# In the layer pipeline, the norm's apply and its multiplies move to the fourth item, and GpSimd's root behind the unit's first mask

**Trace summary.** The page is one execution under the profiler, slowest core; times in us unless marked ns, Lnnn a source line. Parts: engine busy times, 40 slices in busy tenths (PEclk is TensorE's granted clock), DMA queues, the critical chain, the costliest instruction groups (busy, mean ns, idle before and its releaser), DMA issues.

```text
span 5330.8 us, 114063 instructions
## 1 busy us (share of the span) xinstructions
PE 4408.5 (83%) x43126; PEld 2610.7 (49%) x43126; DVE 3292.6 (62%) x14115; ACT 2603.4 (49%) x5100; POOL 1823.8 (34%) x3734
## 2 busy tenths in 40 slices
PE   3779999999999999984669999788770069999999
PEld 3634555555555555543633446455540034446777
DVE  3177777777777777754047772399899957772111
ACT  0336777777777777761324553444440024553333
POOL 3055666666666666662223221000000022220000
PEclk9879999999999999995768998888885568997999
DMA  3600000000000000001511000100100000000000
GB/s 95 163 11 4 2 12 2 2 12 2 6 8 2 12 2 6 2 2 30 165 29 41 1 1 1 25 13 13 31 17 17 0 12 1 1 1 3 5 5 7
DMA packets 125108, 101.75 MB, mean 19 GB/s; under 512 B 22384, under 2 KB 103568, under 8 KB 124560
## 3 DMA queue, kind: packets, MB, share of 16 engines
q1 hardware_dynamic: 119952, 85.00, 5.8%
q0 software_dynamic: 4608, 9.45, 0.8%
HBM read 74.56 MB, written 19.86 MB: 18 GB/s over the span
## 4 chain that ended last, share of the span: by engine, by line
PE 58%; DVE 19%; ACT 7%; POOL 7%; issue 5%; another core or an unknown queue 1%; DMA 1%; SPq 0%; POOLq 0%; DVEq 0%; ACTq 0%; PEldq 0%
PE ps L1746 6%; PE ps L1738 6%; PE ps L1317 5%; PE ps L1357 5%; PE ps L1302 4%; PE ps L1502 4%; PE ps L1514 4%; PE ps L1278 3%; PE ps L1288 3%; PE ps L1543 2%; PE ps L1187 2%; ACT arena L1928 2%; ACT arena L1910 2%; PE ps L1231 2%; DVE arena L2824 2%
## 5 line engine op out<-in xcount | busy, mean ns | idle before, releaser
L2294 DVE CUSTOM_DVE_ANT_0 arena<-ps,mask_win 128x256 f32<-128x256 f32 (+1 forms) x3072 | 1009.3, 387 | 258.5 <-PE ps L1302 256.7
L1910 ACT ACTIVATE arena<-ps 128x512 f32<-128x512 f32 (+1 forms) x1536 | 752.0, 543 | 567.6 <-PE ps L1317 558.5
L1317 PE MATMUL ps<-arena 32*64 32x384 f32 (+2 forms) x6144 | 743.8, 478 | 74.2 <-ACT arena L1910 73.8
L1302 PE MATMUL ps<-arena 32*64 32x192 f32 (+2 forms) x12288 | 696.6, 324 | 14.4 <-DVE arena L2294 13.8
L1746 PEld LDWEIGHTS ps<-w,arena 128*128 128x128 f32 x4096 | 545.1, 195 | 266.3 <-issue 223.4
L2174 ACT ACTIVATE arena<-ps,eb 128x512 f32<-128x512 f32 x512 | 352.2, 689 | 547.0 <-PE ps L1738 546.9
L2467 DVE CUSTOM_DVE_ANT_0 arena<-ps,mask_cau 128x512 f32<-128x512 f32 (+3 forms) x1024 | 446.7, 487 | 255.3 <-PE ps L1502 252.9
L2027 ACT ACTIVATE arena<-ps 128x512 f32<-128x512 f32 (+2 forms) x768 | 363.1, 526 | 463.9 <-PE ps L1514 463.7
L1746 PE MATMUL ps<-w,arena 128*128 128x128 f32 x4096 | 551.7, 279 | 26.4 <-ACT arena L2174 26.4
L990 POOL TENSOR_SCALAR_AFFINE_SELECT arena<-arena 128x1024 f32<-128x1024 f32 x384 | 420.9, 1096 | 395.4 <-ACT arena L1910 393.8
L1738 PE MATMUL ps<-arena,w 128*128 128x512 f32 x1024 | 535.3, 606 | 0.4
(11 more groups left out here) (348 smaller groups left out, 7820.5 us busy)
## 6 DMA issues: line engine op xcount, KB each, us to landing
w<-in_L_w_dram SPq DMA_DIRECT2D x160, 256.0 KB
ys<-arena SPq DMA_DIRECT2D x10, 512.0 KB, 4.4
hs<-arena SPq DMA_DIRECT2D x16, 256.0 KB, 2.3
w<-in_L_w_dram SPq DMA_DIRECT2D x1, 2048.0 KB
scr_k<-arena SPq DMA_DIRECT2D x8, 256.0 KB, 2.3
scr_v<-arena SPq DMA_DIRECT2D x8, 256.0 KB, 2.9
scr_f<-arena SPq DMA_DIRECT2D x8, 256.0 KB, 3.2
arena<-scr_k SPq DMA_DIRECT2D x8, 256.0 KB, 3.6
```

Source lines behind the costliest of these rows:

```text
L1302: m = pe.matmul(ps[64 * h:64 * h + 64, bank, s.at(v) + lo:s.at(v) + hi], Q[p][r][rows, v, q0:q0 + 64], K[p][r][rows, s.k0 + lo:s.k0 + hi], ...
L1317: m = pe.matmul(out[64 * h:64 * h + 64, :, lo:hi], K[p][r][rows, t.k0 + lo:t.k0 + lo + 64], Q[p][r][rows, 0:2, t.q0 + lo:t.q0 + hi], start ...
L1910: act.activation(PTs[m % L.SLOTS][:, k * w:(k + 1) * w], bank[:, 0:w], exp, scale=-1.0)\
L2294: x = dve.tensor_tensor_reduce(out=seen, in0=bank[:, s.at(v):s.at(v) + s.kw], in1=mask, scale=1.0, scalar=NO_SCORE, op0=ALU.add, op1=ALU.m ...
```

**Starting point.**

| | us |
|---|---|
| median of 3 runs | 5259.65 (5256.86 to 5270.74) |
| profiled execution, span on the core | 5330.8 |
| PE busy | 4408.5 (83%) |
| DVE busy | 3292.6 (62%) |
| ACT busy | 2603.4 (49%) |
| POOL busy | 1823.8 (34%) |

**Computes.**

```
x = _ln(x, norm_in_g, norm_in_b) + pos_emb
for l in range(LAYERS):                      # 6 layers, 16 heads of width 8
    keys = concatenate([past, x], axis=1)    # one extra key in front
    q, k, v = x @ Wq.T + bq, keys @ Wk.T + bk, keys @ Wv.T + bv
    scores = where(valid, q k / sqrt(8), neg)   # window: 0 <= delta <= 125
    o = softmax(scores) v @ Wo[l].T + bo[l]
    x = _ln(x + o, ln1_g[l], ln1_b[l])
    ff = gelu(x @ W1[l].T + b1[l]) @ W2[l].T + b2[l]
    x = _ln(x + ff, ln2_g[l], ln2_b[l])
```

**Change tried.** In each unit, POOL's `root` moves from in front of the first mask to behind it, and `affine` from behind the second item's mask to behind the fourth's. ACT's `apply` moves from behind the second item's first pair of exponentials, (1, 0), to behind the fourth item's first pair, (3, 0). No instruction is added or removed, and PE's, DVE's and SP's lists stay as they are.

```diff
--- before.py
+++ after.py
@@ -1020,12 +1020,12 @@
                     for r in range(2):
                         kind, b = (1, s - 2) if r == 0 else (2, s - 3)
                         normed = 0 <= b < L.STAGES
-                        if normed:
-                            root(kind, b)
                         for i in range(L.ITEMS):
                             if s < L.STAGES:
                                 select(L.ITEMS * (2 * s + r) + i)
-                            if i == 1 and normed:
+                            if i == 0 and normed:
+                                root(kind, b)
+                            if i == 3 and normed:
                                 affine(kind, b)
                             enter(0, s, r, i)
 
@@ -1964,7 +1964,7 @@
                             shared(u, i, half)
                             if (i, half) == (0, 1) and u + 1 < L.UNITS:
                                 pad_probs(u + 1)
-                            if (i, half) == (1, 0):
+                            if (i, half) == (3, 0):
                                 kind, b = (1, s - 2) if r == 0 else (2, s - 3)
                                 if 0 <= b < L.STAGES:
                                     apply(kind, b)
```

**Forecast.** PE was taken to bound the layer pipeline, delayed at (2, 0) by ACT's applies. Gains of 81 (periods), 13 (clock) and 9 (tail) less 3 (front) made 100 us: 5259.65 to 5160 us, range 5105 to 5225.

**Outcome.** The kernel now needs 1.7% less time.

The changed kernel takes 5169.97 us, the median of three runs (5154.96 to 5176.6); a fourth fell to a granted clock of 0.566 and took 6926.53, and the median of all four is 5173.28, the figure from which the expectations below start. The kernel before takes 5259.17. The ratio is 0.983, with a 95% interval of 0.9809 to 0.9852: 89 us faster where 100 were forecast, 5170 against 5160. The profiled execution spans 5153.2 us. That is 178 less than the profiled one before, which was itself 71 us over its median, so I compare the two traces by stretches and not by their spans: 34 of the 178 lie ahead of the layer pipeline and 47 behind it, where nothing was changed.

The account below looks back on a forecast made before the run.

Parts of the forecast that it names:

- The chain of waits: At (2, 0), PE's scores wait for exponentials behind ACT's apply at (1, 0), losing 1.58 us even and 2.03 odd.
- What is given back at the odd (0, 0): The even apply at (3, 0) delays the second exponentials, so PE gives back 0.80 of the 1.58 us gained.
- The root in front of the second masks: In the odd unit POOL's 4.85 us root delays the second item's masks; PE's values start 0.93 us late.
- The covers: Moved work hides in idle time: POOL's even multiplies with 0.15 us to spare, ACT's odd apply with 0.03.
- The rival in which it isn't hidden: Odd apply not hidden in ACT's gap: the period gains only 0.33 us, 5227 us in all; chance 0.15.
- The period: One even apply to the next: 1.88 us shorter than 42.10, near 40.2; 81 us over 43 periods.
- The clock: Granted-clock drops behind the odd (2, 0), 1.6 us each in 16 of 43 units: 13 us gained, bounds 0 and 26.
- The tail and the front: Behind the last exponentials, 9 of 12.1 us of L1898 waits gained; in the first stage with a norm, 3 lost.
- POOL and ACT not late: Rival: both new waits vanish because the rows' distances hold slack; 5073 us, chance 0.11.
- POOL bounding the odd unit: Rival: from the fourth mask on, POOL's chain is 1.9 us longer, using up the periods' gain; 5244 us, chance 0.06.
- The clock's rival: New waits at odd (0, 0) and odd second values each bring a 1.6 us drop: slower, 5285 us, chance 0.06.

Follow-up runs that it names:

- e6_even_apply_early: Changed kernel with the even apply moved to the end of (0, 1), its root before the first mask and multiplies behind that mask: 5128.23 us.
- e5_odd_root_in_even: Changed kernel with the even root before its unit's first mask and the odd root in the even unit behind its second mask: 5128.0 us.
- e8_tail_only: Kernel before with apply and multiplies at the fourth item only from stage 48 on, root where it was: 5246.55 us, ratio 0.998.
- e1_root_front: Changed kernel with POOL's root back in front of the unit's first mask, apply and multiplies still at the fourth item: 5272.3 us.
- e4_even_only: Kernel before with the whole change in the even units alone, odd units as before: 5423.64 us, ratio 1.0288.
- e2_root_only: Kernel before with only the root moved behind the unit's first mask, apply and multiplies where they were: 5796.56 us in one run.
- e3_odd_only: Kernel before with the whole change in the odd units alone, even units as before: 5201.79 us, ratio 0.9867.
- e7_both: Changed kernel with even apply, root and multiplies moved early, and the odd root behind the even unit's fourth mask: 5085.53 us.

**Why the prediction was right.**

**The chain of waits.** That ACT's apply at (1, 0) held PE's turned scores at (2, 0) is shown: both waits are gone, and the even (2, 0) takes 0.90 and the odd one 0.95 us. I had said 0.83. Of the 0.07 and 0.12 more, the second costs nothing: PE waits for L995 behind it anyway.

**What is given back at the odd (0, 0).** Forecast 0.80, measured 0.86 against an unhindered half. Moving the apply away gains 0.66 of it (e6_even_apply_early). I had expected a wait for L1910 there, and the trace names DVE's maxima (0.16); that the apply is behind it is shown by that run.

**The root in front of the second masks.** Forecast a wait of 0.93 for L995, measured 1.01, and e5_odd_root_in_even takes it away with the root. That it costs nothing in the even unit holds too: no wait for L995 stands there.

**The covers.** The multiplies at the even unit's end had 0.15 us of cover by my working; POOL idles 0.23 there. The odd apply had 0.03; ACT idles 1.13 behind it, more than I had said, since the wait for L995 moves its next exponentials later: without that wait (e5_odd_root_in_even) the cover is 0.04. The rival in which it isn't hidden didn't come.

**The period.** Forecast 40.22, measured 40.38, from 42.10. Of the 81 us that I gave to 43 periods 74 came. I counted the gain in 43 periods only. The last stage gained too, 4.1 us up to its last exponentials, and the sum had no term for it.

**The clock.** Forecast 13 of 26 us. The 43 periods exceed 43 x 40.38 = 1736.3 by 15.2, where the excess was 25.7: 10.5 gained. In both, 1.8 of the excess isn't the clock: every eighth period, four in all, is 0.44 us longer even without a fall (42.53 before, 40.83 now), and my 1.6 us a drop had left that in. Against the old order's other execution (e8_tail_only, an excess of 20.4) only 5.2 are gained, so the direction is shown and the size isn't; that 13 came near 10.5 is partly luck. The falls went from 16 (or 12) to 8, and they moved to the place where PE now waits. Behind the new wait, of two periods:

```profile
622.00:630.00 8.00, 7.00 (x56) 3.75 (x56) 3.50 (x19) 5.54 (x12) 5.82 (x7) 0.79 0.01 3
662.40:670.40 8.00, 7.01 (x84) 3.76 (x82) 4.73 (x27) 6.86 (x15) 7.09 (x8) 1.00 0.01 2
```

The rule of the Trainium skill that the prediction weighed ("TensorE: Matmul & The Clock Gate", section "A second HAM failure mode: psum-queue depth-cycling"), that short idles between groups make the clock swing, agrees with this much: the falls persist with a single wait of 1.0 us a period, and in e5_odd_root_in_even, without it, there are none. That they would multiply and decide the sign, as the rival had it, did not come at waits of this length. With longer ones they multiplied, to 28 in e1_root_front and to one in every period in e4_even_only, but they didn't decide the sign there: e4_even_only would be slower without them too, by the 43.8 us of its sum against 42.1.

**The tail and the front.** Forecast 9 for the tail; 8.0 by the kernel with that part alone and 9.5 in the changed kernel. The front was forecast at 3 lost, and up to the fifth stage 1.8 are lost. From the first exponentials of the third stage, the first with a norm, to those of the fourth, 56.0 us became 59.9 (the old order took 54.2 in e8_tail_only). The same stage takes 57.7 in e1_root_front, with the root in front. So a loss is there, somewhat larger than forecast, but some 2 of it go with the root's place, which I had priced at nothing, and that the rest is the multiplies isn't shown. The fourth stage gives 1.7 back.

**The rivals.** POOL and ACT not late (5073 us): wrong for this order, since both waits were there, and nearly what the version without them reaches (5085). POOL bounding the odd unit: e1_root_front shows it, one item earlier, with the periods' gain used up. (By the terms of the sum this rival's 16 us should have been 13 + 9 - 3 = 19.) The clock's rival: falls in every period are what e2_root_only and e4_even_only show beyond their sums.

The profiled pipeline gained 96 us and the medians differ by 89. The kernel before's profiled execution was slower than its other runs, the changed kernel's was its fastest, and the old order's 43 periods differ by 7.5 us between two executions, so the 7 us between the two figures tell nothing more.

**What to carry to other kernels.**

When queues are written by hand, take one period and move an instruction into the engine's longest idle time of that period, and then walk each queue behind it once more: what it is moved past is late by its length, and what is late next has a row. A part of a change can cost time alone and gain with its partner, so try parts in pairs before one is dropped: the even part alone makes the kernel slower (1.029), and on top of the odd part it takes the period from 41.23 to 40.38 us. (The two ratios, 0.987 and 0.983, are too near each other to show it.) A root that needs data long ready belongs in the idle time of the unit before, not in front of a mask that someone waits for.

**What the runs showed of the hardware.**

The granted clock fell behind waits of PE of about 1.0 us, and not in every period: in 8 of the 43 periods of the changed kernel, in 7 of e6_even_apply_early and 4 of e3_odd_only, which have the same wait for L995, and in 16 and 12 with the old order, whose odd wait for L1910 is 1.0 us too. It fell in none where the longest recorded wait was 0.5 (e5_odd_root_in_even) or 0.2 us (e7_both). With waits of 2.8 us it fell in 28 of 43 (e1_root_front), with 3.6 us in every period (e4_even_only), and with waits of 4.3 and 6.1 us twice in every period (e2_root_only).

A short fall cost 1.5 us in the changed kernel (41.91 against 40.38) and 1.2 in e1_root_front (43.3 against 42.15), a longer one 2.2 in e1_root_front (44.35) and 3.6 in e3_odd_only (44.87 against 41.23). So a wait of a few us can cost PE more than its own length.
